# Expert results scattered with addition into one row per token, in a routed conv, attention and experts kernel

## What was changed

`ys` gets one row per token (2,048) and 256 rows for padding. SP writes `t2` into the token rows, block by block, as it becomes ready. The scatters add to what is there. The scatters of one slot wait until those of the slot before have landed, the first until the rows are set. The output loads become two, of the two-block size, with half the bytes in all; PE transposes them without `t2`.

```diff
-YS_ROWS = PAIRS + XS_ROWS
+YS_ROWS = TOKENS + ROWS
-        yfin = sb("yfin", [P, BLOCKS, 2, TOPK, 2, C])
+        yfin = sb("yfin", [P, BLOCKS, 2, 2, C])
+        def of_tokens(count):
+            return ys[0:TOKENS].rearrange("(p n j) c -> n p (j c)", p=P, n=BLOCKS // count)
 # SP
+            sp.dma_start(ys[TOKENS:YS_ROWS, :], fill[0:ROWS, 0:C]).then_inc(S["sums_set"], 16)
+            def set_sums(n):
+                sp.wait_ge(S["t2"], n + 1)
+                sp.dma_start(of_tokens(1)[n], t2[:, n].rearrange("p t c -> p (t c)")).then_inc(S["sums_set"], 16)
+            for n in range(BLOCKS - 1):
+                set_sums(n)
             sp.wait_ge(S["table"], 2)
...
+            set_sums(BLOCKS - 1)
             sp.wait_ge(S["table"], 4)
...
-            rows = ys[0:PAIRS].rearrange("(p n j) c -> n p (j c)", p=P, n=BLOCKS)
-            for n in range(BLOCKS):
-                sp.dma_start(yfin[:, n].rearrange("p h k b c -> p (h k b c)"), rows[n]).then_inc(fin_in[n], 16)
+            for m in range(BLOCKS // 2):
+                sp.dma_start(yfin[:, 2 * m:2 * m + 2].rearrange("p n h b c -> p (n h b c)"),
+                             of_tokens(2)[m]).then_inc(fin_in[m], 16)
 # POOL
             for s in range(SLOTS):
                 pool.wait_ge(S["gated"], s + 1)
+                if s:
+                    pool.wait_ge(ys_out[(s - 1) % YRING], ys_landed(s - 1))
+                else:
+                    pool.wait_ge(S["sums_set"], 16 * (BLOCKS + 1))
                 for a in range(parts(s)):
                     dest = xsl[:, s % XRING, a, DEST:DEST + 1].bitcast(U32)
                     g.indirect_dma_start(ys, bass.IndirectOffsetOnAxis(ap=dest, axis=0),
-                                         yrow[:, s % YRING, a, :], None).then_inc(ys_out[s % YRING], 16)
+                                         yrow[:, s % YRING, a, :], None, compute_op=ALU.add).then_inc(ys_out[s % YRING], 16)
 # PE
-            for n in range(BLOCKS):
-                for i in range(2):
-                    t.matmul(bank[n][:, i * P:(i + 1) * P], t2[:, n, 2 * i:2 * i + 2].rearrange("p b c -> p (b c)"), ident,
-                             start=i == 0, stop=False, is_transpose=True)
             keep_busy(WARM_END, 5)
             for n in range(BLOCKS):
-                pe.wait_ge(fin_in[n], 16)
-                for k in range(TOPK):
-                    for i in range(2):
-                        last = t.matmul(bank[n][:, i * P:(i + 1) * P], yfin[:, n, i, k].rearrange("p b c -> p (b c)"), ident,
-                                        start=False, stop=k == TOPK - 1 and i == 1, is_transpose=True)
+                pe.wait_ge(fin_in[n // 2], 16)
+                for i in range(2):
+                    last = t.transpose(bank[n][:, i * P:(i + 1) * P], yfin[:, n, i].rearrange("p b c -> p (b c)"), ident)
```

More of the change, by code:

```diff
@@ L215, in build @@
         moved_zero upto hops first2 first first_row passed passed_x s_sum table T_ready xT_ready up_ready silu_ready h_ready down_done ysb_ready
-        half_folded tok_ready gated ys_in fin_ready out_ready stored""".split()
+        half_folded tok_ready gated ys_in sums_set fin_ready out_ready stored""".split()
         S = {n: ctx.enter_context(nc.semaphore(n)) for n in stages + others}
@@ L221, in build @@
         ys_out = [ctx.enter_context(nc.semaphore(f"ys_out{i}")) for i in range(YRING)]
-        fin_in = [ctx.enter_context(nc.semaphore(f"fin_in{p}")) for p in range(BLOCKS)]
+        fin_in = [ctx.enter_context(nc.semaphore(f"fin_in{p}")) for p in range(BLOCKS // 2)]
         block = ctx.enter_context(nc.Block())
@@ L311, in _ @@
             g.iota(xrow[:, :, :, :, DEST].rearrange("p n (h b) k -> p (n h) b k", b=2).bitcast(I32),
-                   [[2 * TOPK, BLOCKS * 2], [1, 2], [2, TOPK]], base=0, channel_multiplier=BLOCKS * TILES * TOPK).then_inc(S["dest_set"], 1)
+                   [[2, BLOCKS * 2], [1, 2], [0, TOPK]], base=0, channel_multiplier=BLOCKS * TILES).then_inc(S["dest_set"], 1)
             pool.wait_ge(S["pads_zero"], 1)
@@ L1087, in _lay_out @@
     fill = np.zeros((XS_ROWS, ROW), f)
-    fill[:, DEST] = (PAIRS + np.arange(XS_ROWS, dtype=np.int32)).view(f)
+    fill[:, DEST] = (TOKENS + np.arange(XS_ROWS, dtype=np.int32) % ROWS).view(f)
     return {"x": x, "packed": packed, "wspan": wspan.reshape(P, TAPS * P), "wall": wall, "fill": fill}
```

## The program it belongs to

```python
t = t + _L1_ffn_ref(_ln_t(t), router_w, w1, w2, w3)
# in _L1_ffn_ref, with flat = the normalised tokens:
topk_probs, topk_idx = jax.lax.top_k(probs, 2)
topk_probs = topk_probs / (sum(topk_probs) + 1e-09)
h = jax.nn.silu(flat @ w1[e].T) * (flat @ w3[e].T)
y = h @ w2[e].T
out = sum over the two experts e of gate * y
```

## The kernel as it stood

| | before |
|---|---|
| median of the runs | 202.73 us |
| profiled execution, its own time | 201.64 us |
| its span in the trace | 199.8 us |
| granted TensorE clock, mean | 0.983 |
| PE busy | 180.5 us (90%) |
| DVE busy | 113.6 us (57%) |
| ACT busy | 115.4 us (58%) |
| POOL busy | 81.9 us (41%) |
| chain that ended last, by engine | PE 74%, ACT 12%, DVE 5%, issue 4%, POOL 3%, DMA 1% |

### One profiled run, no edit

One profiled execution on the slowest core, in us unless ns is written; L12 is line 12 of the kernel. 1 busy time (PEld: TensorE's weight loads), 2 busy tenths in 40 slices (PEclk: granted clock), 3 DMA queues, 4 the chain that ended last, 5 costly groups with the idle time before them and its releaser, 6 DMA issues.

```text
span 199.8 us, 4558 instructions
## 1 busy us (share of the span) xinstructions
PE 180.5 (90%) x1521; PEld 130.0 (65%) x1526; DVE 113.6 (57%) x442; ACT 115.4 (58%) x319; POOL 81.9 (41%) x91
## 2 busy tenths in 40 slices
PE   6899999999978858787999999999999999889794
PEld 2477785785643623546777777777777778777643
DVE  2584485596884871779655555555555655565200
ACT  2002667589678674046666666666666667677002
POOL 7111002220788877637533333333444455313500
PEclk9987999999999999999999999999999999999789
DMA  5999000000000106656923347364354548440063
GB/s 146 340 372 335 32 2 0 0 5 0 20 20 22 30 21 184 230 159 201 287 96 83 124 145 249 76 231 137 91 198 141 143 148 262 145 139 16 14 193 129
DMA packets 11646, 25.80 MB, mean 129 GB/s; under 512 B 3382, under 2 KB 6582, under 8 KB 11496
## 3 DMA queue, kind: packets, MB, share of 16 engines
q1 hardware_dynamic: 9352, 23.16, 36.3%
q0 software_dynamic: 2272, 2.36, 3.6%
HBM read 22.63 MB, written 7.55 MB: 151 GB/s over the span
## 4 chain that ended last, share of the span: by engine, by line
PE 74%; ACT 12%; DVE 5%; issue 4%; POOL 3%; DMA 1%; SPq 0%; DVEq 0%; ACTq 0%; POOLq 0%
PE bank L944 18%; PE bank L960 14%; PE bank L945 10%; PE bank L751 5%; PE bank L805 4%; PE bank L928 3%; PE bank L835 3%; PE bank L851 3%; ACT n L377 2%; PE bank L868 2%; ACT xrow L377 2%; PE bank L976 2%; PE bank L885 1%; POOL ln_rs L329 1%; PE bank L860 1%
## 5 line engine op out<-in xcount | busy, mean ns | idle before, releaser
L944 PE MATMUL bank<-xT,wbuf 64*128 64x256 f32 (+2 forms) x288 | 56.6, 336 | 3.8 <-ACT xT L432 2.0
L351 POOL DMA_INDIRECT ys<-yrow,xsl x39 | 37.4, 959 | 53.4 <-DVE yrow L721 48.6
L730 DVE TENSOR_TENSOR hbuf<-hbuf,bank 128x256 f32<-128x256 f32 (+2 forms) x72 | 36.9, 515 | 38.2 <-ACT hbuf L448 30.5
L945 PE MATMUL bank<-xT,wbuf 64*128 64x256 f32 (+2 forms) x288 | 58.6, 342 | 0.0
L944 PEld LDWEIGHTS bank<-xT,wbuf 64*128 64x128 f32 x288 | 45.0, 187 | 12.0 <-issue 11.8
L945 PEld LDWEIGHTS bank<-xT,wbuf 64*128 64x128 f32 x288 | 44.1, 187 | 0.0
L448 ACT ACTIVATE hbuf<-bank 128x512 f32<-128x512 f32 (+1 forms) x48 | 24.8, 517 | 24.1 <-PE bank L945 23.5
L339 POOL DMA_INDIRECT xs<-xrow,pos x32 | 31.2, 977 | 17.4 <-issue 9.1
L960 PE MATMUL bank<-hbuf,wbuf 128*64 128x256 f32 (+1 forms) x288 | 30.6, 348 | 0.0
L751 PE MATMUL bank<-busy 128*128 128x512 bf16 x78 | 22.4, 420 | 2.0 <-DVE busy L662 1.5
L960 PEld LDWEIGHTS bank<-hbuf,wbuf 128*64 128x64 f32 x288 | 17.3, 136 | 8.1 <-issue 2.6
(11 more groups left out here) (157 smaller groups left out, 255.6 us busy)
## 6 DMA issues: line engine op xcount, KB each, us to landing
wbuf<-in_wall SPq DMA_DIRECT2D x24, 576.0 KB, 3.9
xs<-in_fill SPq DMA_DIRECT2D x4, 1138.5 KB, 12.9
yfin<-ys SPq DMA_DIRECT2D x4, 256.0 KB, 3.6
xsl<-xs SPq DMA_DIRECT2D x15, 66.0 KB, 1.8
ys<-yrow,xsl POOLq DMA_INDIRECT x39, 2.4
xin<-in_x SPq DMA_DIRECT2D x4, 128.0 KB, 3.7
xs<-xrow,pos POOLq DMA_INDIRECT x32, 2.3
out<-y_out SPq DMA_DIRECT2D x4, 128.0 KB, 1.8
```

Of the source, the lines that this page charges most:

```text
L351: g.indirect_dma_start(ys, bass.IndirectOffsetOnAxis(ap=dest, axis=0), yrow[:, s % YRING, a, :], None).then_inc(ys_out[s % YRING], 16)
L730: last = v.tensor_tensor(hbuf[:, q % HRING, 0:wide2], hbuf[:, q % HRING, 0:wide2], bank[PAIRS_UP + i][:, 0:wide2], ALU.mult)
L944: t.matmul(bank[i][:, to], wbuf[0:C, s % WRING, col:col + P], xT[0:C, s % 2, low], start=True, stop=True)
L945: last = t.matmul(bank[PAIRS_UP + i][:, to], wbuf[C:P, s % WRING, col:col + P], xT[C:P, s % 2, high], start=True, stop=True)
```

## A guess before measuring

The bound was the matrix unit, then serial scatters from 158.4 us: last landing 198.2 + output loads 3.6 + tail 3.7 = 205.5 against 199.8, adding 5.7 us to 202.7. Forecast 208.4 us, range 202.5 to 217.5.

## On the chip

New time over old: 1.2135, so slower.

The changed kernel takes 245.54 us (median of 10 runs, 243.8 to 249.02), the kernel before 202.72 us beside it: the ratio is 1.2135, 95% interval 1.2076 to 1.2194. It is slower by 43 us. The profiled execution took 246.57 us, with a span of 244.7 us and a mean granted clock of 0.876.

The account below looks back on a forecast made before the run.

Parts of the forecast that it names:

- A second serial chain stands beside the matrix unit: While slots run: the matrix unit sets the pace, and each slot's scatters start only when the previous slot's have landed.
- A pair takes 1.26 + L, a single takes L: Time per slot in the scatter chain: 1.26 us plus one issue-to-landing time for two scatters, one landing time for one.
- L = 3.0 us: Estimated time from an adding scatter's issue to its landing: the plain scatter's 2.4 us plus reading the destination.
- the chain binds only from 158 us on, over twelve links: From the pair at 158.4, three pairs and nine singles in series: 158.4 + 3 x 1.26 + 12 x 3.0 = 198.2.
- this case, at L = 3.5: At a 3.5 us landing pairs do not fit either; all 24 slots form one chain from 102.7, ending near 216.
- The strongest way to no slowdown: Addition free, landing 2.4 us: last landing 193.0, end 200.3, 0.5 us more, cancelled by smaller loads; within 1% had chance 0.19.
- The end: After the last landing: output loads 3.6 us, then 4.6 us less half of the last transposes' 1.9, so 3.7.
- Writing `t2` to DRAM is off the path: Claimed that the added writes of `t2` to DRAM do not lie on the path that sets the time.

## Looking back

### Why the prediction was wrong

Forecast were 208.4 us (202.5 to 217.5), measured 245.5. The direction was right, the size far off: 5.7 us more were forecast, 43 came.

The main cause of the outcome is the order between the scatters, which became a serial chain through all 24 slots: with adding scatters into separate rows the kernel took 206.3 us without the order, 247.9 us with each slot waiting for the one before, and 204.9 us with each waiting for the one two before. A link is longer than the slot that feeds it: 6.2 us for a pair of scatters where PE delivers one every 4.64, and 4.3 us for a single where it delivers one every 3. Three things make it long: the order's own turnaround, the addition, and the weight loads that run beside it. With plain scatters in order the kernel took 229.2 us, and with the weight loads cut from 576 to 32 KB as well 208.9 us.

Point by point:

- *A second serial chain stands beside the matrix unit, and its length decides.* Right. 26% of the chain that ended last is DMA, where it was 1%.
- *A pair takes 1.26 + L, a single takes L, with L from issue to landing.* This step failed, in three terms. First, the turnaround was left out: from a landing to the next issue it takes 0.7 us, at every link (226.55 + 3.10 = 229.65, and the next issue is at 230.38). Second, 1.26 was the distance between two plain scatters; adding ones are 1.86 us apart, since each occupies GpSimd for 1.56 us in place of 0.96.
- *L = 3.0 us, from a plain landing of 2.4 us plus an estimate for reading the destination.* Third, L was mis-sized, though not for an adding scatter that lands alone, which took 3.0 to 3.3 us. The ones that the chain waits for do not land alone: beside the weight load of 576 KB that the same landing releases, the second scatter of a pair took 3.3 to 3.8 us in 12 of 15 pairs, and singles up to 5.1. With plain scatters and the order kept the kernel took 229.2 us, with the weight loads cut to 32 KB as well 208.9 us; with adding scatters and the loads cut, 236.1. The 2.4 us was a median between two kinds of landing: in the trace of the kernel before, nine landings on record took 2.1 to 2.3 us and nine 3.1 to 4.3.

  In the prediction's own sum, with L = 3.0 and all 24 slots in the chain, the last landing is at 102.7 + 15 x 4.26 + 9 x 3.0 = 193.6. The turnaround adds 23 x 0.7 = 16 us, the spacing 15 x 0.6 = 9, and L itself, at 3.62 on average over the chain, 15. That makes 233.6, and with the first scatter 3.8 us late 237.4, where the trace has 237.3.
- *Pairs fit into their slots at L = 3.0, so that the chain binds only from 158 us on, over twelve links.* Wrong as a consequence: 1.86 + 3.5 + 0.7 = 6.1 us is more than 4.64, so all 24 slots were in it. The prediction had this case, at L = 3.5, but ended it near 216, since turnaround and spacing were missing.
- *The strongest way to no slowdown: the addition costs the transfer nothing, and then the chain keeps up until the last three slots.* The run with plain scatters in order took 229.2 us, so even that would not have saved it. By the prediction's own numbers the chain would also have fallen behind near 160 us, where three steps are 3.0 to 3.4 us long and a link of 1.26 + 2.4 is longer; it would have caught up by 180, so the sum stands.
- *The end: output loads 3.6 us, then 3.7 us.* Right in sum, 7.3 us, by luck: two errors of 1.0 us cancel. The transposes started 2.6 us after the issue of the loads, and from there to the end it took 4.7 us. Half the transposes did not take half the time: eight took 1.97 us at a granted clock of 0.50, the lower of the two levels, after PE had been idle for 13 us, where sixteen took 1.91 us at 1.00 in the kernel before.
- *Writing `t2` to DRAM is off the path.* Right: the kernel without these writes, in order and adding, took as long (247.9 us).

The profiled execution of the changed kernel also began its scatters 3.8 us late (106.5 us). Its clock was at 0.50 between 15 and 20 us, where it was 0.78 before, and it was 3 us behind by 25 us, ahead of any write of `t2`. The kernel with plain scatters in order writes `t2` in the same way; its clock was at 1.00 in that stretch, and its first scatter started at 102.3 us. So this is not the change's doing, as far as these runs tell, and small beside 43 us.

The Trainium skill says (DMA: Bandwidth & Descriptors, Rules for kernel authors) that an accumulate reads its destination and writes it later, with nothing holding the bytes in between, and that one must wait for the earlier DMA's semaphore. That is why the order can't simply be dropped where two experts add to one token's row; no run here tried it. The same page of the Trainium skill (Latency and other measured facts) puts the access to HBM at 0.2 us on average and 2 us at high load. The traces agree in direction only: a plain scatter landed in 2.14 us alone and in up to 5.79 us beside a weight load, a rise of 3.65 us where the two figures lie 1.8 us apart.

What stays open: single long landings (4.75 us at 180.7 us with adding scatters and the weight loads cut, when others took 3.1), and whether the loads delay the scatter by the queues or by the memory.

### What to carry to other kernels

Before a transfer is put in order behind the one before it, compare the link with the pace of its producer, and count the link in full: GpSimd's time for every transfer in it but the last, the landing, and the 0.7 us from landing to next issue. Take the landing not from a median over all transfers, which here lay between two kinds of landing, but from those that run beside what the same landing releases. The transfers of two slots under way in place of one took the whole price away (247.9 to 204.9 us), so an order that leaves two independent chains, for example into two sets of rows, is worth looking for; it was not tried with shared rows.

### What the runs showed of the hardware

- An indirect scatter of 128 rows of 256 bytes with addition took GpSimd 1.56 us in place of 0.96, moved in 144 packets in place of 32, and landed alone mostly in 3.0 to 3.3 us in place of 2.1.
- With adding scatters, waiting for the landing of the slot before cost 42 us, and waiting for that of two slots before nothing that the runs resolve (247.9 and 204.9 us, against 206.3 without a wait).
- Beside a weight load of 576 KB, the second plain scatter of a pair landed in 3.6 to 5.8 us in 13 of 15 pairs, where it took 2.1 alone. For the plain ones in order this was worth some 20 us, for the adding ones 9.
- Eight transposes at a granted clock of 0.50 took as long as sixteen at 1.00 (1.97 and 1.91 us).
